# Weight quantisation with two buffers, one exponential per key tile with a mask multiply for every tile, and reciprocals of the softmax sums on 128 partitions

## What was changed

The load buffer and the output buffer of the weight quantisation become two each, with the waits moved to the next use of the same buffer. The two exponentials of a key tile become one over 128x1024 with one constant bias; every tile is multiplied by the mask, which now holds the full exp(bias), and the setup of the two saturated bias tables goes. The row sums are brought onto 128 partitions by 4 elements for each query group and head, inverted there as 128x32, and brought back to two partitions by eight transfers of the sync queue.

```diff
@@ -256,10 +256,13 @@
         oTu = carve(0, 128, 2048, F32)
         recB = carve(2048, 128, 2048, F32)
         denst = carve(4096, 128, 1024, F32)
-        pairden = carve(5120, 2, 2048, F32)
+        pairdenP = carve(5120, 128, 32, F32)
+        pairrecP = carve(5184, 128, 32, F32)
         pairrec = carve(7168, 2, 2048, F32)
         gselch = carve(0, NUM_BUCKETS, 512, F32)
         wchunk = carve(512, 128, 2048, F32)
+        wchunk2 = carve(4096, 128, 2048, F32)
+        qst_o2 = carve(50944, 128, 1024)
 
         PS = es.enter_context(nc.psum_tensor("PS", [128, 4096], F32))
         ps = [PS[:, 512 * i:512 * (i + 1)] for i in range(8)]
@@ -325,34 +328,6 @@
         for h in range(N_HEADS):
             r.dma("sync", "dS", vt_dram[80 * h + 64:80 * h + 80, :], onesr2k)
 
-        bt_ = _bucket_table()
-        blo_, bhi_ = int(bt_[0]), int(bt_[2047 + 2048])
...
-        r.wait("tensor", "S", scb)
         for c in range(GN // 512):
             gl = r.dma("sync", "dS", gselch, gsel_c[:, 512 * c:512 * (c + 1)])
             r.wait("tensor", "dS", gl)
@@ -363,7 +338,7 @@
             tv = r.inc("tensor", "T")
             r.wait("scalar", "T", tv)
             E("scalar", lambda S: S.activation(out=gstage, in_=PS[0:N_HEADS, 0:512],
-                                               func=AF.Exp, bias=nrel15[0:N_HEADS],
+                                               func=AF.Exp, bias=zeroc[0:N_HEADS],
                                                scale=1.0))
             sc = r.inc("scalar", "S")
             r.wait("tensor", "S", sc)
@@ -384,6 +359,12 @@
                 sv = r.dma("sync", "dS", w_dst[sl, :], st)
                 r.wait("gpsimd", "dS", sv)
 
+        wbufs = (wchunk, wchunk2)
+        wbg = {0: None, 1: None}
+        obufs = (qst_o, qst_o2)
+        obg = {0: None, 1: None}
+        wq_state = {"g": 0, "o": 0}
+
         def wquant(w_src, w_dst, nrows, ncols, scol):
             CW = 2048 if ncols % 2048 == 0 else 1024
             nch = nrows // 128
@@ -392,11 +373,17 @@
             r.inc("vector", "V")
             for ch in range(nch):
                 for cc in range(ncc):
-                    ld = r.dma("sync", "dS", wchunk[:, 0:CW],
+                    bi = wq_state["g"] % 2
+                    wq_state["g"] += 1
+                    buf = wbufs[bi]
+                    if wbg[bi]:
+                        for sn_, v_ in wbg[bi]:
+                            r.wait("sync", sn_, v_)
+                    ld = r.dma("sync", "dS", buf[:, 0:CW],
                                w_src[128 * ch:128 * (ch + 1), CW * cc:CW * (cc + 1)])
                     r.wait("vector", "dS", ld)
-                    E("vector", lambda V, CW=CW: V.reduce_sum(
-                        stc["tmp"][:], wchunk[:, 0:CW], axis=mybir.AxisListType.X,
+                    E("vector", lambda V, CW=CW, buf=buf: V.reduce_sum(
+                        stc["tmp"][:], buf[:, 0:CW], axis=mybir.AxisListType.X,
                         apply_absolute_value=True))
                     VD()
                     if cc == 0:
@@ -408,7 +395,7 @@
                             out=wsum[:, ch:ch + 1], in0=wsum[:, ch:ch + 1],
                             in1=stc["tmp"][:], op=ALU.add))
                     vv = r.inc("vector", "V")
-                    r.wait("sync", "V", vv)
+                    wbg[bi] = [("V", vv)]
             E("vector", lambda V: V.drain())
             E("vector", lambda V, n=nch: V.reduce_sum(
                 wsumt[:], wsum[:, 0:n], axis=mybir.AxisListType.X))
@@ -446,30 +433,40 @@
             r.wait("vector", "S", sc)
             for ch in range(nch):
                 for cc in range(ncc):
-                    ld = r.dma("sync", "dS", wchunk[:, 0:CW],
+                    bi = wq_state["g"] % 2
+                    wq_state["g"] += 1
+                    buf = wbufs[bi]
+                    if wbg[bi]:
+                        for sn_, v_ in wbg[bi]:
+                            r.wait("sync", sn_, v_)
+                    ld = r.dma("sync", "dS", buf[:, 0:CW],
                                w_src[128 * ch:128 * (ch + 1), CW * cc:CW * (cc + 1)])
                     r.wait("scalar", "dS", ld)
-                    E("scalar", lambda S, CW=CW: S.activation(
-                        out=wchunk[:, 0:CW], in_=wchunk[:, 0:CW], func=AF.Identity,
+                    E("scalar", lambda S, CW=CW, buf=buf: S.activation(
+                        out=buf[:, 0:CW], in_=buf[:, 0:CW], func=AF.Identity,
                         bias=halfc[:], scale=rscol[:]))
                     sc = r.inc("scalar", "S")
-                    r.wait("sync", "S", sc)
                     r.wait("vector", "S", sc)
                     for sub in range(CW // 1024):
                         ssl = slice(1024 * sub, 1024 * (sub + 1))
-                        floor_chain(wchunk[:, ssl], qst_t[:], 1)
+                        oi = wq_state["o"] % 2
+                        wq_state["o"] += 1
+                        ob = obufs[oi]
+                        if obg[oi] is not None:
+                            r.wait("vector", "dS", obg[oi])
+                        floor_chain(buf[:, ssl], qst_t[:], 1)
                         VD()
-                        E("vector", lambda V: V.scalar_tensor_tensor(
-                            out=qst_o[:], in0=qst_t[:], scalar=-1.0, in1=ones_big,
+                        E("vector", lambda V, ob=ob: V.scalar_tensor_tensor(
+                            out=ob[:], in0=qst_t[:], scalar=-1.0, in1=ones_big,
                             op0=ALU.max, op1=ALU.min))
                         vv = r.inc("vector", "V")
                         r.wait("sync", "V", vv)
                         sv = r.dma("sync", "dS",
                                    w_dst[128 * ch:128 * (ch + 1),
                                          CW * cc + 1024 * sub:CW * cc + 1024 * (sub + 1)],
-                                   qst_o[:])
-                        r.wait("vector", "dS", sv)
-                    r.wait("scalar", "dS", sv)
+                                   ob[:])
+                        obg[oi] = sv
+                    wbg[bi] = [("S", sc), ("V", vv)]
 
         wquant(w1_in, w1q_dram, HID, D, s1col)
         wquant(w2_in, w2q_dram, D, HID, s2col)
@@ -693,6 +690,7 @@
 
                 sc_hist = {}
                 vv_hist = {}
+                pv_hist = {}
                 dminus_, dplus_ = _sat_range()
                 def tclass(kt, qg):
                     dlo = 128 * kt - 512 * qg - 511
@@ -720,43 +718,26 @@
                                 tile_position=(64, 0)).then_inc(h_, 1))
                             ewg = ew[kt % 3]
                             r.wait("scalar", "T", tv_s)
-                            if (qg, kt - 3) in pv_hist if 'pv_hist' in dir() else False:
+                            if (qg, kt - 3) in pv_hist:
                                 r.wait("scalar", "T", pv_hist[(qg, kt - 3)])
-                            cls = tclass(kt, qg)
-                            bq = 0 if cls != "hi" else N_HEADS
-                            E("scalar", lambda S, ewg=ewg, j=j, hp=hp, bq=bq: (
-                                S.activation(
-                                    out=ewg[:, 0:512],
-                                    in_=PS[:, 1024 * j:1024 * j + 512],
-                                    func=AF.Exp,
-                                    bias=bcol_sb[:, bq + 2 * hp:bq + 2 * hp + 1],
-                                    scale=1.0),
-                                S.activation(
-                                    out=ewg[:, 512:1024],
-                                    in_=PS[:, 1024 * j + 512:1024 * (j + 1)],
-                                    func=AF.Exp,
-                                    bias=bcol_sb[:, bq + 2 * hp + 1:bq + 2 * hp + 2],
-                                    scale=1.0)))
+                            E("scalar", lambda S, ewg=ewg, j=j: S.activation(
+                                out=ewg[:, 0:1024],
+                                in_=PS[:, 1024 * j:1024 * (j + 1)],
+                                func=AF.Exp, bias=neg40c[:], scale=1.0))
                             sc_hist[(qg, kt)] = r.inc("scalar", "S")
-                            if cls == "mid":
-                                r.wait("vector", "S", sc_hist[(qg, kt)])
-                                off = U0 - (128 * kt - 512 * qg)
-                                E("vector", lambda V, ewg=ewg, off=off: V.tensor_tensor(
-                                    out=ewg[:, 0:512], in0=ewg[:, 0:512],
-                                    in1=m_e[:, off:off + 512], op=ALU.mult))
-                                E("vector", lambda V, ewg=ewg, off=off: V.tensor_tensor(
-                                    out=ewg[:, 512:1024], in0=ewg[:, 512:1024],
-                                    in1=m_o[:, off:off + 512], op=ALU.mult))
-                                vv_hist[(qg, kt)] = r.inc("vector", "V")
-                            else:
```

(32 more changed lines are left out.)

## What the kernel has to compute

```python
# inputs: [16, 2048, 1024], 16 heads of 64
def attn(inputs):                      # inputs = layernorm(x)
    q, k, v = (split_heads(inputs @ W) for W in (Wq, Wk, Wv))
    bias = rel_emb[bucket(mem - ctx)]  # 32 buckets, saturated at long distances
    p = softmax(einsum('bnqd,bnkd->bnqk', q, k) + bias)
    return merge_heads(einsum('bnqk,bnkd->bnqd', p, v)) @ Wo

def quant_weight(w):                   # w1: [4096, 1024], w2: [1024, 4096]
    s = clip(mean(abs(w)), 1e-5, None)
    return clip(round(w / s), -1.0, 1.0) * s

def ffn(x):
    h = gelu(quant_act(x) @ quant_weight(w1).T)
    return quant_act(h) @ quant_weight(w2).T

x = x + attn(layernorm(x))
x = x + ffn(layernorm(x))
```

## Where the time went without the edit

| | |
|---|---|
| time, median of 3 runs | 10249.54 us (10243.63 to 10258.8) |
| profiled execution | 10245.92 us, span 10244.4 us |
| mean granted TensorE clock, 8 cores | 0.717 to 0.720 |
| busy share TensorE / VectorE / ScalarE | 30% / 28% / 23% |
| chain that ended last, by engine | DVE 23%, DMA 20%, ACT 15%, PE 14%, sync queue 10% |
| exponentials (L728, L734) | 1024 + 1024 of 128x512, mean 687 and 679 ns |
| mask multiplies (L744, L747) | 352 + 352 of 128x512, mean 425 and 420 ns |
| sums of absolute values (L398) | 32 of 128x1024, mean 1220 ns; 16 of 128x2048, mean 2286 ns |

### Profiler output for the unedited kernel

The page is one execution under the profiler, slowest core; times in us unless marked ns, Lnnn a source line. Parts: engine busy times, 40 slices in busy tenths (PEclk is TensorE's granted clock), DMA queues, the critical chain, the costliest instruction groups (busy, mean ns, idle before and its releaser), DMA issues.

```text
span 10244.4 us, 47801 instructions; the slowest of 8 cores (10219.8 to 10244.4 us)
## 1 busy us (share of the span) xinstructions
PE 3047.9 (30%) x10521; PEld 951.0 (9%) x10656; DVE 2878.7 (28%) x3376; ACT 2333.0 (23%) x3497; POOL 78.7 (1%) x164
## 2 busy tenths in 40 slices
PE   0000001455555430013314414545455300033235
PEld 0000000111111110001101101111111100011112
DVE  0343541011111114626640120111111136266500
ACT  0000000354455400002210002544555000022100
POOL 0000000000000000000000000000000000000000
PEclk9999999776677665556657757777777655566668
DMA  3212112200000022020012222000000230200132
GB/s 69 87 54 95 55 57 60 43 13 17 21 13 13 26 86 74 28 60 21 25 45 78 70 62 47 13 13 20 17 13 13 77 92 28 60 21 25 31 81 73
DMA packets 643472, 459.28 MB, mean 45 GB/s; under 512 B 527862, under 2 KB 560760, under 8 KB 635000
## 3 DMA queue, kind: packets, MB, share of 16 engines
q1 hardware_dynamic: 634488, 447.54, 14.9%
q0 software_dynamic: 8704, 8.66, 0.6%
HBM read 209.23 MB, written 143.79 MB: 34 GB/s over the span
## 4 chain that ended last, share of the span: by engine, by line
DVE 23%; DMA 20%; ACT 15%; PE 14%; SPq 10%; issue 8%; ACTq 6%; DVEq 5%; PEldq 0%; PEld 0%; POOL 0%; another core or an unknown queue 0%; POOLq 0%
SPq L103 9%; ACTq L92 6%; ACT AR L728 6%; PE PS L993 4%; DMA ARF<-w_in 4%; DVE qst_b L287 3%; DVEq L273 3%; DVE qst_u L295 3%; DVE qst_c L282 3%; PE PS L655 2%; DVE ARF L799 2%; ACT qst_t L956 2%; DVE AR L309 2%; ACT AR L925 1%; PE PS L681 1%
## 5 line engine op out<-in xcount | busy, mean ns | idle before, releaser
L919 PE MATMUL PS<-AR 128*128 128x512 bf16 x1976 | 506.8, 421 | 2429.9 <-DMA AR<-xq_dram 1556.9
L744 DVE TENSOR_TENSOR AR<-AR 128x512 bf16<-128x512 bf16 x352 | 149.7, 425 | 3023.3 <-ACTq L92 3023.3
L728 ACT ACTIVATE AR<-PS,bcol_sb 128x512 bf16<-128x512 f32 x1024 | 703.5, 687 | 303.4 <-issue 198.9
L734 ACT ACTIVATE AR<-PS,bcol_sb 128x512 bf16<-128x512 f32 x1024 | 695.5, 679 | 0.0
L993 PE MATMUL PS<-AR 128*128 128x512 bf16 x1942 | 452.0, 389 | 742.4 <-DMA AR<-hq_dram 678.5
L760 PE MATMUL PS<-AR 128*65 128x512 bf16 x1024 | 471.8, 461 | 502.0 <-ACTq L92 320.4
L712 PE MATMUL PS<-AR 64*128 64x512 bf16 x1024 | 472.0, 486 | 139.1 <-ACTq L92 139.1
L717 PE MATMUL PS<-AR 64*128 64x512 bf16 x1024 | 474.1, 488 | 0.0
L767 PE MATMUL PS<-AR 128*65 128x512 bf16 x1024 | 469.6, 459 | 0.0
L603 PE MATMUL PS<-AR 128*128 128x512 bf16 x439 | 135.0, 455 | 1119.6 <-DMA AR<-wv_bf 1054.3
L919 PEld LDWEIGHTS PS<-AR 128*128 128x128 bf16 x2016 | 211.8, 106 | 2725.8 <-issue 2535.6
(11 more groups left out here) (120 smaller groups left out, 4181.9 us busy)
## 6 DMA issues: line engine op xcount, KB each, us to landing
ARF<-w_in SPq DMA_DIRECT2D x64, 512.0 KB
ARF<-w_in SPq DMA_DIRECT2D x32, 1024.0 KB
xtile<-x_in SPq DMA_DIRECT2D x64, 512.0 KB
hq_dram<-AR SPq DMA_DIRECT2D x32, 1024.0 KB
AR<-g_dram SPq DMA_DIRECT2D x32, 992.0 KB
x_dram<-x1t SPq DMA_DIRECT2D x32, 512.0 KB
xtile<-x_dram SPq DMA_DIRECT2D x32, 512.0 KB
xtile<-x_dram SPq DMA_DIRECT2D x64, 256.0 KB
```

Of the source, the lines that this page charges most:

```text
L728: S.activation(out=ewg[:, 0:512], in_=PS[:, 1024 * j:1024 * j + 512], func=AF.Exp, bias=bcol_sb[:, bq + 2 * hp:bq + 2 * hp + 1], scale=1.0),
L734: S.activation(out=ewg[:, 512:1024], in_=PS[:, 1024 * j + 512:1024 * (j + 1)], func=AF.Exp, bias=bcol_sb[:, bq + 2 * hp + 1:bq + 2 * hp + ...
L919: E("tensor", lambda T, tt=tt, dc=dc, hg=hg: T.matmul(ps[hg], xqT[dc][:, 128 * tt:128 * (tt + 1)], w1qT[dc][:, 512 * hg:512 * (hg + 1)], s ...
```

## Measured

The edit saved 3.0% of the run time.

The kernel with the change took 9933.55 us (median of 8 runs, 9928.01 to 9962.02) against 10243.5 us before, measured beside it; the ratio is 0.9698, with a 95% interval of 0.9688 to 0.9709. That is 310 us less. The prediction was 9,920 us.

A forecast was written before the change was run, and what follows sets the result against it. The prediction took two stages, each bound by its own chain rather than a busy engine. Savings of 88 + 110 + 8 + 100 + 65 - 45 = 326 us gave 9,920 us, 8 times in 10 between 9,830 and 10,020.

The forecast's parts named there:

- The sums of absolute values: Summing pass of the weight quantisation: with two buffers the next load leaves once the last has landed, saving 88 us.
- The quantising pass: Weight quantisation, second pass: one store of about 2.3 us leaves the path in each of 48 chunks, saving 110 us.
- The setup of the bias tables: Setup before the weight stage: dropping the two bias tables takes some 8 us with it.
- The reciprocals: Attention, 16 times on the chain: 12.94 us becomes 0.5 plus 6 for transfers and landing, saving about 100 us.
- The fused exponential: Attention loop: at most about 0.15 us saved per iteration, in under half of 1024 iterations, 65 us.
- The multiplies of every tile: Attention: 672 added multiplies run beside the loop, but the last product waits some 0.95 us more, 48 times: minus 45.
- The rival: Attention loop: multiplies make three buffers the limit at the lower clock, 672 periods reach about 2.0 us; about 10,330 us, chance 0.03.

## Review

### Why the prediction was right, and which of its terms were not

The total was right to 14 us (9,920 against 9933.55 us), and the mechanisms named carry it; two of its terms were wrong by about 50 and 60 us in opposite directions. That these two cancelled is luck; without it the total would have been off by up to about 60 us. The main cause of the 310 us is that three stretches on the path got shorter: the weight stage by 147 us (sums 85, quantising 62, mean of eight cores), the attention loop by 128 us, of which the ends of the query groups give back 37, and the reciprocals by 91 us. Run alone, the weight buffers gave -147 us, the reciprocals -76 us, and the loop -48 us.

- **The sums of absolute values: 88 us forecast, 85 measured.** With two buffers only the load is left between two loads: 3.63 us per w1 chunk and 5.03 per w2 chunk, from 5.02 and 7.83.
- **The quantising pass: 110 us forecast, 62 measured.** This term was mis-sized. The prediction knew that the load stays behind the store in the queue, and took one whole store of 2.3 us out of each chunk. What leaves is 1.3 us: of the 2.08 us between the store's issue and the load's, 0.49 remain, and a load that runs beside a store takes about 0.3 us longer to its user (3.70 against 3.38 us). That the order of the queue holds the rest is shown: issuing the next load before the chunk's work, with no buffer added, took another 126 us off the kernel, 121 of them in this pass. The Trainium skill, "DMA: Bandwidth & Descriptors", section "Rules for kernel authors", asks to issue the DMA early and to wait for its semaphore late; a second buffer alone did not do that here, and the run that did agrees with the rule.
- **The setup of the bias tables: 8 us forecast, 2.4 measured** where the first cast weights are stored and the second cast starts (70.87 us after the start instead of 73.29), and nothing is left of it at the end of the casts (271.7 us against 268.8 before). Most of what was removed ran beside another load or only moved: the activation table load of 1.28 us comes with the next exponential.
- **The reciprocals: 100 us forecast, 91 measured.** 12.94 us became 0.35, and eight small transfers put 5.18 us of issue and a landing behind it; 13.16 us between reciprocal and first use became 7.54.
- **The fused exponential: 65 us forecast, 128 measured.** The gain per tile was right: 1.52 to 1.37 us. The step that failed is the number of tiles. The prediction saw matmuls fill 1.54 us at the lower clock and gave the gain to under half of the tiles, without a count. TensorE does need 1.53 us there, but ScalarE meets that limit late: every query group starts with the scores of three tiles computed ahead, so the first three periods take 1.32, 1.32 and 1.38 us on the mean in spite of the lower clock, and the clock is full again after the scores of 5 to 7 tiles. Counted in the trace, 101 of 960 periods per core ran at 1.53 us (between 1.50 and 1.60), where a mean granted clock of 0.825 in the loop puts 35% of its time at the lower level. The Trainium skill, "ScalarE: Activation LUTs", section "What ACT_TABLE_LOAD costs", gives an activation with a bias column as about 280 ns plus 0.833 ns per element, an estimate of 1133 ns for 1024 elements and 707 for 512; the trace has 1113 and 687 and agrees within 3%. It saves less than one such fixed part here, since two neighbouring exponentials overlapped: they took 1.27 us together, and 0.15 us went.
- **The multiplies of every tile: 45 us loss forecast, 37 measured** between the two kernels, at the ends of the groups, where the last product now waits for VectorE. Leaving out the 672 added pairs of multiplies again shortened the ends by 51 us and the periods by 14 us; the end of a group without them, 4.67 us, is shorter than before's 4.89. The rival, that the ring of three buffers would become the limit with a period of 2.0 us in 672 tiles, did not come true. What the multiplies cost in the loop, 14 us, comes, as far as the traces show, from another wait: the first product of a group waits for its multiply, 3.02 us after the first scores instead of 2.28, and that uses up most of the lead with which the group starts.

What stays open: the casts and the sums of w1, which do the same in all these kernels but for the buffers, were slower in every kernel that had the change of the attention loop. The w1 sums took 156.7 and 156.4 us without it and 163.5 with it; with two buffers 106.6 without and 113.8, 113.7 and 122.0 with it (means of eight cores). In the w1 sums the loads themselves are slower, evenly over the chunks and on every core (with two buffers they start 3.63 us apart against 3.40). It is part of why the loop alone gained 48 us and not 90. No run looked for its cause.

### What to carry to other kernels

A second buffer hides a load only if the load is issued before the work it should hide behind: look in the timeline for what stands ahead of it in its queue, and take the prefetch for granted only when the issue itself has moved (the quantising pass lost 62 us against 183 here, for the same two buffers). Do not give a saving to a guessed share of a loop: count the tiles in which the slower engine really ends the wait, since a lead at the start of a group can cover most of the slow stretch. Work put on an idle engine costs at the ends of the pipeline, where nothing runs beside it: 672 added pairs of multiplies, 0.76 us each, cost 37 us in place of 511.

### What the runs showed of the hardware that was not expected

- Eight transfers from 128 partitions of 4 floats to one row, 2 KB each, held the sync queue for 5.18 us, 0.65 us each, where a load of 512 KB was issued in 0.33 us.
- A reciprocal over the same 4096 floats took 12.94 us on 2 partitions and 0.35 us on 128.
- In the loop TensorE ran at the lower level of its clock (0.5, 1.2 GHz) at the start of 499 of the 512 query groups of the eight cores, after the last two tiles, which have products alone, and 2.59 us of idle time during the copies, and at the full level after the scores of 5 to 7 tiles; the mean granted clock of the loop was 0.825, and 0.807 before, where the whole span has 0.717.
